# Flamingo block: the depthwise convolution of the state-space layer written as shifted projections on TensorE

## The diff under test

The convolution leaves VectorE. A new load brings the taps, repeated on all 128 partitions (128 x 4 x 256 in f32, 512 KB), fourth in the queue and ahead of x. VectorE multiplies them once by the input weights (128 x 1024). PE then makes each (h, e) piece with four matmuls that accumulate in PSUM, one for each tap, on shifted columns, sixteen matmuls where four stood, and ScalarE reads `u` straight from PSUM. The orders of PE, ScalarE and VectorE in the opening are changed with it; the second half's `delta` and `du` on VectorE are taken apart and put partly into rounds 1 and 3 of the loop. Three seams are reordered: into the attention (copy and rests of keys and context moved later on ScalarE and GpSimd, `x_lo` earlier on VectorE), out of the attention (`router_top` later in the last step on VectorE), and in the feed-forwards (GpSimd's row statistics behind the weight rests).

```diff
@@ place
+    tapw = place("W0", "m_tap_w", [P, 4, DM])
@@ LOADS
-        ("ctxT", ctxT, 0, "ctx"), ("m_in", m_in, 0, "ctx"), ("small", small, 0, "small"),
+        ("ctxT", ctxT, 0, "ctx"), ("m_in", m_in, 0, "ctx"), ("small", small, 0, "small"), ("taps", tapw, 0, "taps"),
         ("x", x, 0, "x"), ("m_xw", m_xw, 0, "ssm"), ("m_dtw", m_dtw, 0, "ssm"),
@@ TensorE, ssm
-            for h in range(2):
-                for e in range(2):
-                    mm(ps[:, 4 * h + e, :], m_in[:, e * P:(e + 1) * P], ctxT[:, h * HALF:(h + 1) * HALF],
-                       start=True, stop=True).then_inc(S("m_x"), 1)
+            def convolved(h, e):
+
+                pe.wait_ge(S("m_taps"), 1)
+                dst, src = (a.rearrange("p (b l) -> p b l", b=2) for a in (ps[:, 4 * h + e, :], ctxT[:, h * HALF:(h + 1) * HALF]))
+                for s_ in range(4):
+                    last = mm(dst[:, :, s_:DM], tapw[:, 3 - s_, e * P:(e + 1) * P], src[:, :, 0:DM - s_], start=s_ == 0, stop=s_ == 3,
+                              skip_group_check=True)
+                last.then_inc(S("m_x"), 1)
+
+            convolved(0, 0)
+            convolved(0, 1)
             loaded(pe, "m_xw", "m_dtw")
             for h in range(2):
+                if h == 0:
+                    convolved(1, 0)
                 for e in range(2):
                     pe.wait_ge(S("m_u"), 2 * h + e + 1)
                     last = mm(ps[0:XW, 2 + 4 * h, :], m_xw[:, e, :], u[h][:, e, :], start=e == 0, stop=e == 1)
                 last.then_inc(S("m_dbl"), 1)
+                if h == 0:
+                    convolved(1, 1)
                 pe.wait_ge(S("m_dts"), h + 1)
@@ ScalarE, ssm
-                act.wait_ge(S("m_conv"), 2 * h + e + 1)
-                A(u[h][:, e, :], dlt[h][:, e, :], ACT.Silu, bias=small[:, c_cb + e:c_cb + e + 1]).then_inc(S("m_u"), 1)
+                act.wait_ge(S("m_x"), 2 * h + e + 1)
+                A(u[h][:, e, :], ps[:, 4 * h + e, :], ACT.Silu, bias=small[:, c_cb + e:c_cb + e + 1]).then_inc(S("m_u"), 1)
...
             low_rank(0)
+            gate(0)
             inputs(1, 0)
-            gate(0)
             magnitude(0)
+            gate(1)
             inputs(1, 1)
-            gate(1)
             low_rank(1)
             exponential(0)
             magnitude(1)
@@ ScalarE, from the end of ffn0 into attn1
-            loaded(act, "ctk")
-            act.wait_ge(S("q_hq"), NT - 1)
-            copy(ctkh[:, :, :], ctk[:, :, :]).then_inc(S("a_ctkh"), 1)
...
             norm_T(1, (6, 5), xTh)
+            loaded(act, "ctk")
+            act.wait_ge(S("q_hq"), NT - 1)
+            copy(ctkh[:, :, :], ctk[:, :, :]).then_inc(S("a_ctkh"), 1)
@@ VectorE, ssm
-            conv(0, 0)
-            conv(0, 1)
+            loaded(dve, "m_in", "taps")
+            V.tensor_tensor(tapw[:, :, :], tapw[:, :, :], bc(m_in[:, :].unsqueeze(1), [P, 4, DM]), ALU.mult).then_inc(S("m_taps"), 1)
             loaded(dve, "x")
             stats(0)
-            conv(1, 0)
             gate_scales(0)
             stats(1)
-            conv(1, 1)
+            split(0)
             gate_scales(1)
-            split(0)
...
             delta(0)
-            delta(1)
+            dve.wait_ge(S("m_inv"), 2)
+            dve.wait_ge(S("m_rem"), 2)
+            link(V.tensor_tensor(du[1][:, :, :], du[1][:, :, :], SOFTPLUS[1][0][:, :, :], ALU.mult))
@@ VectorE, rounds of the loop
+                if g == 1:
+                    link(V.tensor_tensor(dlt[1][:, :, :], dlt[1][:, :, :], du[1][:, :, :], ALU.subtract))
+                if g == 3:
+                    inputs_scaled(1)
@@ VectorE, ffn0, last tile (and no longer at the head of attn1)
                     first_key_norms()
+                    x_lo(1, (6, 5), xTh, xTl)
@@ VectorE, attn1
-                if i == HEADS2 - 1:
-                    router_top(1, 0)
...
                 if i == HEADS2 - 2:
                     router(1, 0)
+                if i == HEADS2 - 1:
+                    router_top(1, 0)
                 dve.wait_ge(S("a_exp"), i + 1)
@@ GpSimd, end of ffn0
                 parts(0)
-                key_weights_lo(2)
                 rstd_of()
                 parts(1)
-                key_weights_lo(3)
-                context_lo(1)
                 norms(0)
@@ GpSimd, attn1
+                    if i in (1, 2):
+                        key_weights_lo(i + 1)
+                    if i == 4:
+                        context_lo(1)
@@ GpSimd, feed-forwards
-                    side(2 * g)
                     if g + 2 < FN:
                         gu_lo(g + 2)
                     if g + 1 < FN:
                         d_lo(g + 1)
+                    side(2 * g)
                     side(2 * g + 1)
@@ GpSimd, rounds of the loop
-                    pool.wait_ge(S("m_du"), 2 if g else 1)
+                    pool.wait_ge(S("m_du"), 2 if g >= NS else 1)
```

More of the change, by code:

```diff
@@ L1352, in ssm @@
             V.tensor_scalar(gqk[:, :], small[:, c_gq:c_gq + 1], small[:, c_gk:c_gk + 1], SCALE, ALU.mult, ALU.mult).then_inc(S("gqk_ready"), 1)
[L1353 to L1364, removed]
             def gate_scales(h):
@@ L1404, in delta, with inputs_scaled @@
                 link(V.tensor_tensor(dlt[h][:, :, :], dlt[h][:, :, :], du[h][:, :, :], ALU.subtract))
+                inputs_scaled(h)
+            def inputs_scaled(h):
                 V.tensor_tensor(du[h][:, :, :], dlt[h][:, :, :], u[h][:, :, :], ALU.mult).then_inc(S("m_du"), 1)
-            conv(0, 0)
-            conv(0, 1)
+            loaded(dve, "m_in", "taps")
+            V.tensor_tensor(tapw[:, :, :], tapw[:, :, :], bc(m_in[:, :].unsqueeze(1), [P, 4, DM]), ALU.mult).then_inc(S("m_taps"), 1)
             loaded(dve, "x")
             stats(0)
-            conv(1, 0)
             gate_scales(0)
             stats(1)
-            conv(1, 1)
+            split(0)
             gate_scales(1)
-            split(0)
             plus_one(0)
@@ L1608, in attn1 @@
         def attn1(k, last_outputs):
-            x_lo(1, (6, 5), xTh, xTl)
             def key_norms(i):
@@ L2058 @@
     arrays = {
+        "taps": np.ascontiguousarray(np.broadcast_to(f["L0_xattn_conv_w"].T[None], (P, 4, 256))),
         "x": rows(x), "ctk": rows(ctx), "ctxT": ctx.T, "small": small,
```

## The program it belongs to

```python
def _ssm_forward(hidden_states, z, in_proj_w, conv_w, conv_b, x_proj_w, dt_proj_w, dt_proj_b, A_log, D):
    b = hidden_states.shape[0]
    x = jnp.einsum('ed,bld->bel', in_proj_w, hidden_states)
    xp = jnp.pad(x, ((0, 0), (0, 0), (DC - 1, 0)))
    xc = jax.lax.conv_general_dilated(xp, conv_w[:, None, :], window_strides=(1,), padding='VALID', dimension_numbers=('NCH', 'OIH', 'NCH'), feature_group_count=DI)
    u = jax.nn.silu(xc + conv_b[None, :, None])
    x_dbl = jnp.einsum('ke,bel->bkl', x_proj_w, u)
    dt_lo = x_dbl[:, :DR]
    Bm = x_dbl[:, DR:DR + DS]
    Cm = x_dbl[:, DR + DS:]
    delta = jax.nn.softplus(jnp.einsum('er,brl->bel', dt_proj_w, dt_lo) + dt_proj_b[None, :, None])
    A = -jnp.exp(A_log)
    ...
    state = state * dA + (d_t * u_t)[..., None] * B_t[:, None, :]
    y_t = jnp.einsum('ben,bn->be', state, C_t)
```

## Baseline

| | |
|---|---|
| time, median of 3 runs (lowest to highest) | 1022.76 us (1020.96 to 1023.31) |
| profiled execution: its own time, its span | 1021.77 us, 1019.2 us |
| busy share of the span: PE, VectorE, ScalarE, GpSimd | 90%, 71%, 63%, 48% |
| shares of the chain that ended last: PE, VectorE, GpSimd, issue, ScalarE | 51%, 13%, 8%, 7%, 2% |
| load of x, 1,024 KB, issue to landing | 9.2 us |

### Its profile

The page is one execution under the profiler, slowest core; times in us unless marked ns, Lnnn a source line. Parts: engine busy times, 40 slices in busy tenths (PEclk is TensorE's granted clock), DMA queues, the critical chain, the costliest instruction groups (busy, mean ns, idle before and its releaser), DMA issues.

```text
span 1019.2 us, 15670 instructions
## 1 busy us (share of the span) xinstructions
PE 913.8 (90%) x5319; PEld 752.0 (74%) x5322; DVE 723.6 (71%) x1301; ACT 645.7 (63%) x1252; POOL 484.5 (48%) x480
## 2 busy tenths in 40 slices
PE   5366667768999999999989999999999999999998
PEld 1022223347899999999977888888878888888887
DVE  7799998994777777777557665786666665666554
ACT  5857765774877777777655676656667644544553
POOL 0166652154666666666434343454344434354342
PEclk8589999796999999999989999999999999999999
DMA  9300100002100000000008611211112500021121
GB/s 294 149 0 1 62 2 0 1 1 79 79 1 1 2 1 2 1 2 2 1 31 291 225 57 52 57 64 58 43 52 63 202 28 1 1 74 52 55 68 45
DMA packets 17466, 55.97 MB, mean 55 GB/s; under 512 B 3057, under 2 KB 4185, under 8 KB 15245
## 3 DMA queue, kind: packets, MB, share of 16 engines
q1 hardware_dynamic: 5197, 34.01, 9.0%
q10 hardware_dynamic: 12192, 20.98, 6.7%
HBM read 53.82 MB, written 1.16 MB: 54 GB/s over the span
## 4 chain that ended last, share of the span: by engine, by line
PE 51%; DVE 13%; POOL 8%; issue 7%; ACT 2%; ACTq 1%; DMA 1%; DVEq 0%; POOLq 0%
PE psum L431 14%; PE psum L433 14%; PE psum L432 14%; POOL a_P L1962 3%; DVE a_max L1678 2%; POOL a_rk L1890 2%; POOL a_rq L1898 2%; DVE psum L1606 1%; PE psum L825 1%; PE psum L749 1%; DVE psum L1809 1%; PE psum L683 1%; DVE bn_st L1293 1%; DVE x_norm L1315 1%; PE psum L785 1%
## 5 line engine op out<-in xcount | busy, mean ns | idle before, releaser
L431 PE MATMUL psum<-x_norm_T_hi,f_wgu_hi 128*128 128x512 f32 x400 | 160.5, 401 | 4.7 <-DVE f_h_lo L1816 2.5
L433 PE MATMUL psum<-x_norm_T_hi,f_wgu_lo 128*128 128x512 f32 x400 | 157.5, 394 | 0.0
L432 PE MATMUL psum<-x_norm_T_lo,f_wgu_hi 128*128 128x512 f32 x400 | 156.8, 392 | 0.0
L431 PE MATMUL psum<-f_wd_hi,f_h_hi 128*128 128x256 f32 x400 | 121.8, 304 | 0.1
L1606 DVE TENSOR_TENSOR psum<-f_silu,psum 128x512 f32<-128x512 f32 x100 | 69.3, 693 | 69.5 <-PE psum L433 46.6
L433 PE MATMUL psum<-f_wd_hi,f_h_lo 128*128 128x256 f32 x400 | 112.9, 282 | 0.0
L432 PE MATMUL psum<-f_wd_lo,f_h_hi 128*128 128x256 f32 x400 | 112.9, 282 | 0.0
L1983 POOL TENSOR_TENSOR m_dBu<-m_du,m_Bs 128x1024 f32<-128x1024 f32 x32 | 76.2, 2382 | 66.2 <-DVE m_du L1405 24.8
L1816 DVE TENSOR_TENSOR f_h_lo<-psum,f_h_hi 128x512 fp32r<-128x512 f32 x100 | 68.9, 689 | 51.9 <-ACT f_h_hi L871 51.3
L1903 POOL TENSOR_TENSOR f_wgu_lo<-f_w,f_wgu_hi 128x512 fp32r<-128x512 f32 x44 | 56.8, 1292 | 92.7 <-ACT f_wgu_hi L871 92.7
L1903 POOL TENSOR_TENSOR f_wgu_lo<-f_wb,f_wgu_hi 128x512 fp32r<-128x512 f32 x36 | 46.6, 1295 | 101.6 <-ACT f_wgu_hi L871 101.6
(11 more groups left out here) (317 smaller groups left out, 2644.2 us busy)
## 6 DMA issues: line engine op xcount, KB each, us to landing
f_cw<-r_rows ACTq DMA_DIRECT2D x38, 256.0 KB, 3.2
f_wb<-in_f1b SPq DMA_DIRECT2D x6, 1152.0 KB, 9.2
f_w<-in_f3w SPq DMA_DIRECT2D x1, 5376.0 KB, 16.9
f_wa<-in_f1a SPq DMA_DIRECT2D x1, 3840.0 KB, 11.7
w_raw<-in_w0raw SPq DMA_DIRECT2D x1, 3072.0 KB, 18.8
f_w<-in_f2w SPq DMA_DIRECT2D x2, 1536.0 KB, 8.9
f_cw<-r_rows ACTq DMA_DIRECT2D x12, 224.0 KB, 3.0
f_cw<-r_rows ACTq DMA_DIRECT2D x12, 192.0 KB, 2.7
```

What stands on the lines that cost most here:

```text
L431: mm(out, wh, xh, start=start, stop=False, **kw)
L432: mm(out, wh, xl, start=False, stop=False, **kw)
L433: return mm(out, wl, xh, start=False, stop=stop, **kw)
```

## Timing with the edit

| | before | changed |
|---|---|---|
| time, median of 4 runs (lowest to highest) | 1022.24 us (1020.96 to 1023.31) | 1030.23 us (1028.12 to 1030.98) |
| profiled execution: its own time, its span | 1021.77 us, 1019.2 us | 1028.12 us, 1026.2 us |
| busy share: PE, VectorE, ScalarE, GpSimd | 90%, 71%, 63%, 48% | 90%, 69%, 63%, 47% |
| chain that ended last: PE, VectorE, GpSimd, issue, ScalarE | 51%, 13%, 8%, 7%, 2% | 50%, 11%, 7%, 7%, 4% |

What follows compares the result with a forecast made beforehand. The prediction took an engine-to-engine chain ending in the second half's step to bound the opening, with nothing later absorbing a delay. Its terms, 10 + 1 - 2.5 - 0.5 = 8 us slower, gave 1031 us, range 1023 to 1037.

Steps and rivals of the forecast that it cites:

- The main cause: Opening: sixteen f32 matmuls where four stood delay the second half's step; nothing later absorbs a delay; 10 us on the path.
- The opening: Everything ahead of the loop: last SiLU at about 34 us instead of 23.15; 10 us put on the path, 8 to 12 likely.
- The start of the matmuls: Opening, TensorE: matmuls start once taps have landed and been multiplied by VectorE, at about 8.3 us.
- The sixteen matmuls: Opening, TensorE: four at the slow rate and twelve at the fast one, 18 us; first expansion reached at about 28.5.
- The other side: Rival: opening costs only 4 us, attention seams return 4 each, about 1019 us; faster by over 0.2% given 0.14.
- plus 1 us: Loop: splitting the second delta moves two VectorE passes of 1.23 us into a loop VectorE nearly fills; 1 us slower.
- the split: Loop start: splitting the second delta lets the first scan start earlier, but ScalarE's weight sums still hold back the second.
- Entering the attention: Attention's entry: normalising, 3.69 us beside GpSimd work that moves away, with the earlier rest of x returns about 2.5 us.
- the 0.5 us: Attention's exit: router's top moves to before the last reciprocal, where it still holds the chain; 0.5 us back.
- The swap in the feed-forwards: Feed-forwards: the reordering there is worth nothing.

## Afterwards

### Why the prediction held, and where its terms did not

The forecast was 1031 us, 8 us slower, and 1030.23 was measured, 8.0 us above the kernel before. The main cause stands: the convolution on TensorE puts twelve more f32 matmuls ahead of the first expansion of the step, on a path that nothing behind it absorbs. The opening alone, in the kernel before, took it from 1022.34 to 1032.06 us; with twelve of the sixteen matmuls left out of the changed kernel, the first half's `du` started at 42.43 us, beside 42.11 before and 51.72 with all sixteen, and the kernel took 1020.17.

Point by point:

- The opening was put at 10 us. It measured 9.6 in the traces and, alone in the kernel before, 9.7 in time. Two errors inside it went against each other. The start of the matmuls was forecast at 8.3 us, though its terms (weights at 4.8, 2 for the taps, a pass of 1.23) add up to 8.0, and came at 9.48, since the taps landed at 8.1. The sixteen matmuls were priced at 18 us, four at the slow pace and twelve at 0.94, and took 15.3: only two ran at the slow pace, and the others came every 0.85 us. So TensorE reached the first expansion at 26.5 us and not at 28.5, and the last SiLU, forecast at about 34, started at 32.80.
- The other side was an opening of 4 us, because TensorE is fast early, with 4 us back from each attention seam. The matmuls did speed up earlier than the forecast had them, yet the opening cost 9.6; the two seams returned 3.0 and 3.6 us in the traces.
- TensorE's late start alone does not explain the loss. VectorE's convolution left the path as the wait for the taps came onto it, and with one matmul for each piece the two cancelled to 0.3 us. Taking the wait away, with all sixteen matmuls on the plain weights, brought the first half's `du` 3.0 us earlier; moving the last SiLU ahead of the first half's magnitudes on ScalarE brought 2.5. These are ways to shorten the same stretch and do not add to the 9.3 us of the matmuls.
- The step that failed first is "plus 1 us" for taking the second half's delta apart and putting two of its VectorE passes into the loop. That the split would win next to nothing at the start was right: with delta made whole again the loop's first product with C came 0.3 us later. That VectorE nearly fills the loop was right too: a round of 3.54 us is a scan of 2.34 and a product of 1.20. But the term was mis-sized. In a full loop two passes of 1.23 us, the price of such a pass ahead of the loop, would already cost 2.5; beside GpSimd's multiplication they took 2.57 each, and with delta made whole again the changed kernel took 1025.43 us, 4.8 less. The trace of the kernel before could have warned of it: one such pass there, beside GpSimd's first multiplication, took 3.26 us.
- Entering the attention, 2.5 us were forecast and 3.0 came back in the traces, 1.9 of them for the reason named: normalising took 3.69 us beside three of GpSimd's rests of weights and context, and 1.79 with two of them moved away.
- The step that failed next is the 0.5 us for moving the router's top on VectorE behind the last maximum of the attention. It was forecast to hold the chain in its new place too. There it takes 2.0 us and ends 1.1 us after the last exponentials, so it does set the last reciprocal; but TensorE is busy without a gap until it takes up what comes of that, 2.9 us later (533.07 and 535.94), and nothing on the chain waits. In its old place it took 4.1 us, as two of its passes stood until GpSimd was done, and TensorE waited 3.08 us for the VectorE pass behind it. From the maximum ahead of the last one to the feed-forwards' second SiLU, the changed kernel made up 3.6 us on the kernel before.
- The swap in the feed-forwards, which puts GpSimd's row statistics behind its weight rests, was called worth nothing. In the traces 2.2 us came back there, 1.6 of them at one tile where TensorE had waited 2.05 us for GpSimd's weight rest and now waits 0.43 for VectorE.

So the total came out this near the forecast partly by luck, because two errors cancelled. The parts of delta cost about 4 us more than forecast (4.8 against 1). The three seams returned about 3 us more by time: alone in the kernel before they made it 6.2 us faster by the medians (5.6 to 9.6 by the interval), against the 3 forecast; by the traces it is about 6 us more. The measured parts, 9.7 and 4.8 and -6.2, sum to 8.3 beside the 8.0 of the whole.

### What to carry to other kernels

Ahead of a serial chain, an engine with free time is not free: count what is added between the chain's first input and its first result, and price a matmul at the rate that the engine has there. A VectorE pass with two inputs in SBUF has to be priced by its neighbour on GpSimd, not by its time alone. And a change of several parts is best run in parts: here one part, the three reordered seams, made the kernel 6.2 us faster by itself and was hidden under two that cost 14.5.

### What the runs showed of the hardware

The passes of VectorE that were moved into the loop ended 1.07 and 1.09 us after the GpSimd multiplication that was running when they began (66.29 and 67.36 us, 75.79 and 76.88), and took 1.23 us alone: they stood until GpSimd was done. The Trainium skill, page "SBUF — State Buffer", section "Who interferes with whom", says that a VectorE instruction with two inputs in SBUF contends with a GpSimd instruction that reads SBUF, that the ports they share are an exclusive lock, and that the order of issue decides who is blocked. The trace agrees: GpSimd's multiplications began 0.85 and 0.87 us ahead of the passes that stood.

The first matmuls of the opening ran at half the pace of the later ones. TensorE's weight loads stand 0.85 us apart until 12.17 us and 0.43 apart from 12.78 on in the changed kernel, where PE had started at 9.48; without the wait for the taps PE started at 4.98, and the wide spacing lasted until 11.0 us. The granted clock reads 1.00, the 2.4 GHz level, in both stretches, so the column does not show this slow start, as these two windows of the changed kernel tell (us, length, busy time of PE, PE's loads, VectorE, ScalarE and GpSimd, granted clock, DMA share, GB/s):

```profile
9.50:12.20 2.70, 2.70 (x4) 1.15 (x5) 0.74 (x3) 0.00 (x0) 0.00 (x0) 1.00 1.06 228
12.80:20.00 7.20, 7.20 (x18) 3.19 (x17) 2.81 (x17) 2.66 (x3) 2.03 (x2) 1.00 1.01 374
```

What ended the slow pace is not shown. Later the column and the pace agree. From 33.50 to 40.00 us it reads 0.50, the 1.2 GHz level, and the second half's expansion took 3.78 us, where the first half's, at 1.00, took 1.98. TensorE had stood idle for 4.00 us before that stretch.

A change of ScalarE's function table took 1.28 us and nothing more, on the path of the first SiLU:

```profile
14.72 1.28 ACT L907 ACT_TABLE_LOAD   x1 [9.27 <-PE psum L443]
...
16.02 0.69 ACT L907 ACTIVATE m_u<-psum,small_params 128x512 f32<-128x512 f32 x1
```

The Trainium skill, page "ScalarE: Activation LUTs", section "What ACT_TABLE_LOAD costs", states 1.28 us for the load and 1.38 us of drain with every switch. The load agrees; the drain does not show here, where the first SiLU starts 0.02 us after the load. Nor does it show where the load stands between busy stretches: a copy ends at 36.81 us, the next load starts at 36.83 and the Exp behind it at 38.13. The measurement decides.

What stays open: in some executions single rounds of the state-space loop take about 1 us longer (up to 1.9), half of a scan waiting for ScalarE's decays. From the seventh product to the last, the profiled executions took 95.7 us (kernel before) to 99.1 us (without the wait for the taps) for the same work, so differences of that size in the loop were not put down to any part of the change.
